# A three-part transformer kernel: the opening without a barrier, rows fetched second, each weight waited for by itself

### What is the reference?

```python
# x: (8, 512, 128) float32
def attn(x, w_q, w_k, w_v, w_o):              # 16 heads of 64, causal
    q, k, v = (einsum('ntc,hdc->nhtd', x, w) for w in (w_q, w_k, w_v))
    a = softmax(mask(q @ k.T / 8))
    return (a @ v).reshape(n, t, 1024) @ w_o
x = x + layernorm(attn(layernorm(x)))
# then two layers of: token shift, local attention (8 heads, window 64, rotary
# positions, normalised q and k), token shift, layernorm, gated feed-forward
x = x + layernorm(ffn_layers(layernorm(x)))
```

### What does the change do?

The barrier and the shared counts of loads go: each load has its semaphore. The DMA order becomes ident, rows of batch 0, w_q, w_k, w_v, causal mask, other rows, w_o, band mask, rope tables; w_v, w_o and the masks land in `xf`. VectorE normalises batch 0's rows. TensorE, ScalarE and VectorE handle the weights in pieces between the first steps of the attention, whose first two slots are written out by hand: the first scores stand ahead of V's second projection, and w_o and the band mask are copied behind the first exponentials. The helper `a_turned`, `a_qk`, `a_scores`, `a_max` and `a_exp` are unchanged; GpSimd sets V's columns of ones behind the first square root.

```diff
-        def barrier(eng, n):
-
-            eng.drain().then_inc(phase, 1)
-            hold(eng, phase, n * 5)
...
+            sp.dma_start(ident[:, :], ident_c).then_inc(s_ident, 16)
             sp.dma_start(x1[:, 0:NT, :], x[0:1]...).then_inc(s_x0, 16)
+            sp.dma_start(raw_q, ...).then_inc(s_q, 16)
+            sp.dma_start(raw_k, ...).then_inc(s_k, 16)
+            sp.dma_start(raw_v, ...).then_inc(s_v, 16)
+            sp.dma_start(raw_causal, causal_c).then_inc(s_causal, 16)
             sp.dma_start(x1[:, NT:BATCH * NT, :], x[1:BATCH]...).then_inc(s_x, 16)
+            sp.dma_start(raw_o, ...).then_inc(s_o, 16)
+            sp.dma_start(raw_band, band_c).then_inc(s_band, 16)
             sp.dma_start(rope[:, 0, :, :, :], ...).then_inc(s_rope, 16)
             sp.dma_start(rope[:, 1, :, :, :], ...).then_inc(s_rope, 16)
-            barrier(sp, 1)
...
+            sp.wait_ge(pre_pe, 4)
             for part in range(PARTS):
                 load(0, part)
...
@@ gpsimd
+            pool.wait_ge(pre_pool, 1)
             first_root(0)
-            first_norm(0, range(NT))
+            for n in range(2):
+                pool.memset(vva[n][0][:, :, :, DK:VROW], 1.0).then_inc(ones_ready, 1)
+                pool.memset(vva[n][1][:, :, :, DK:VROW], 0.0).then_inc(ones_ready, 1)
...
@@ scalar
+            first_weights(0)
+            first_weights(1)
             a_turned(("x", 0))
-            for p in ASLOTS:
+            first_weights(2)
+            first_weights(3)
+            a_qk(0, 0)
+            first_weights(4)
+            first_weights(5)
+            act.wait_ge(s_causal, 16)
+            copy(causal[:, :], raw_causal).then_inc(pre_act, 1)
+            a_qk(0, 1)
+            a_turned(("v", 0, 0))
+            a_exp(0, 0)
+            a_turned(("v", 0, 2))
+            act.wait_ge(s_o, 16)
+            copy(wog[0][:, :, :], raw_o).then_inc(pre_act, 1)
+            act.wait_ge(s_band, 16)
+            copy(band[:, :, :, :], raw_band...).then_inc(pre_act, 1)
+            for p in ASLOTS[2:]:
...
@@ vector
+            dve.wait_ge(s_x0, 16)
             n_at = a_stats(n_step, 0, a_tile(x1, 0), stats0)
             n_at = a_aggregate(n_step, n_at, stats0, mv0)
+            dve.wait_ge(n_rstd, 2)
+            for j in range(NT):
+                dve.tensor_scalar(xh[:, j, :], x1[:, j, :], mv0[:, j, 0:1], rstd0[:, j:j + 1],
+                                  ALU.subtract, ALU.mult).then_inc(xh_ready, 1)
+            first_weights(0)
+            first_weights(1)
             a_turned(("x", 0))
+            first_weights(2)
+            first_weights(3)
+            a_qk(0, 0)
+            first_weights(4)
+            first_weights(5)
+            a_qk(0, 1)
+            a_turned(("v", 0, 0))
+            a_max(0, 0)
+            a_turned(("v", 0, 2))
+            dve.wait_ge(s_x, 16)
+            n_at = a_stats(n_step, n_at, a_tile(x1, 1), stats0)
+            dve.wait_ge(xh_ready, NT)
+            n_at = a_aggregate(n_step, n_at, stats0, mv0)
+            dve.wait_ge(pre_act, 9)
+            low(wog[1][:, :, :], raw_o, wog[0][:, :, :]).then_inc(pre_dve, 1)
             e_at = 0
-            for p in ASLOTS:
+            for p in ASLOTS[2:]:
...
@@ tensor
+            pe.wait_ge(s_ident, 16)
+            pe.wait_ge(s_q, 16)
+            first_weights(0)
+            first_weights(1)
             a_turned(("x", 0))
-            for p in ASLOTS:
+            pe.wait_ge(s_k, 16)
+            first_weights(2)
+            first_weights(3)
+            pe.wait_ge(pre_dve, 2)
+            a_qk(0, 0)
+            pe.wait_ge(s_v, 16)
+            first_weights(4)
+            first_weights(5)
+            pe.wait_ge(pre_dve, 4)
+            a_qk(0, 1)
+            pe.wait_ge(pre_dve, 6)
+            a_turned(("v", 0, 0))
+            a_qk(1, 0)
+            pe.wait_ge(pre_act, 8)
+            a_scores(0, 0)
+            a_turned(("v", 0, 2))
+            for p in ASLOTS[2:]:
```

More of the change, by code:

```diff
@@ L251, in sandwich @@
               for r in range(2)]
-        phase, held = sem("phase"), sem("held")
-        s_qk, s_x0, s_rope = sem("qk_loaded"), sem("x0_loaded"), sem("rope_loaded")
-        s_x, s_const, s_weights, s_out = sem("x_loaded"), sem("const_loaded"), sem("weights_loaded"), sem("out_stored")
+        s_ident, s_x0, s_x, s_rope = sem("ident_loaded"), sem("x0_loaded"), sem("x_loaded"), sem("rope_loaded")
+        s_q, s_k, s_v, s_o = sem("wq_loaded"), sem("wk_loaded"), sem("wv_loaded"), sem("wo_loaded")
+        s_causal, s_band, s_out = sem("causal_loaded"), sem("band_loaded"), sem("out_stored")
         s_lw = sem("layer_weights_loaded")
@@ L295, in sandwich @@
         d_step, d_root, d_normed, d_out = sem("d_step"), sem("d_root"), sem("d_normed"), sem("d_out")
-        def hold(eng, semaphore, value):
-            eng.wait_ge(semaphore, value)
-            eng.sem_inc(held, 1)
-        def barrier(eng, n):
-            eng.drain().then_inc(phase, 1)
-            hold(eng, phase, n * 5)
         def three(pe, acc, left, right, start=True, stop=True):
@@ L321, in sandwich @@
         raw_k = stage[:, H * DK:2 * H * DK].rearrange("p (g c) -> p g c", g=PAIRS)
-        raw_v = sq[:, :].rearrange("p (g c) -> p g c", g=PAIRS)
-        raw_o = qk[0][:, :].rearrange("p (g c) -> p g c", g=PAIRS)
-        raw_causal, raw_band = rot_b[:, 0:P], rot_b[:, P:3 * P]
+        spare = xf[:, 0:BATCH * NT, :].rearrange("p j c -> p (j c)")
+        raw_v = spare[:, 0:H * DK].rearrange("p (g c) -> p g c", g=PAIRS)
+        raw_o = spare[:, H * DK:2 * H * DK].rearrange("p (g c) -> p g c", g=PAIRS)
+        raw_causal, raw_band = spare[:, 2 * H * DK:2 * H * DK + P], spare[:, 2 * H * DK + P:2 * H * DK + 3 * P]
         raw_qkv = stage[:, 0:3 * INNER]
@@ L332, in _ @@
         def _(sp):
[L333 to L339, removed]
+            sp.dma_start(ident[:, :], ident_c).then_inc(s_ident, 16)
             sp.dma_start(x1[:, 0:NT, :], x[0:1].rearrange("b (j p) c -> p (b j) c", p=P)).then_inc(s_x0, 16)
+            sp.dma_start(raw_q, w_q.rearrange("(g a) d c -> (a d) g c", a=2)).then_inc(s_q, 16)
+            sp.dma_start(raw_k, w_k.rearrange("(g a) d c -> (a d) g c", a=2)).then_inc(s_k, 16)
+            sp.dma_start(raw_v, w_v.rearrange("(g a) d c -> (a d) g c", a=2)).then_inc(s_v, 16)
+            sp.dma_start(raw_causal, causal_c).then_inc(s_causal, 16)
             sp.dma_start(x1[:, NT:BATCH * NT, :], x[1:BATCH].rearrange("b (j p) c -> p (b j) c", p=P)).then_inc(s_x, 16)
+            sp.dma_start(raw_o, w_o.rearrange("(g p) c -> p g c", p=P)).then_inc(s_o, 16)
+            sp.dma_start(raw_band, band_c).then_inc(s_band, 16)
             sp.dma_start(rope[:, 0, :, :, :], rope_cos_c.rearrange("(j p) a d -> p j a d", p=P)).then_inc(s_rope, 16)
             sp.dma_start(rope[:, 1, :, :, :], rope_sin_c.rearrange("(j p) a d -> p j a d", p=P)).then_inc(s_rope, 16)
-            barrier(sp, 1)
             def load(l, part):
@@ L451, in _ @@
             pool.memset(mhalf[:, :], -0.5).then_inc(pre_pool, 1)
[L452 to L455, removed]
             def a_root(step, at, m, v, r, root, n):
@@ L707, in copy, with first_weights @@
                 return act.activation(dst, src, ACT.Copy)
-            act.wait_ge(s_qk, 48)
+            act.wait_ge(s_ident, 16)
             copy(ident16[:, :], ident[:, :]).then_inc(pre_act, 1)
[L711 to L716, removed]
-                act.wait_ge(pre_pe, n + 1)
[L718 to L723, removed]
+            def first_weights(n):
+                act.wait_ge(pre_pe, n + 1)
+                if n < 4:
+                    act.activation(wqk[n // 2][0][:, 512 * (n % 2):512 * (n % 2) + 512], bank[n], ACT.Copy,
+                                   scale=DK ** -0.5 if n < 2 else 1.0).then_inc(pre_act, 1)
+                else:
+                    copy(wv[0][:, 512 * (n - 4):512 * (n - 4) + 512], (bank[4], wide[:, 0:T])[n - 4]).then_inc(pre_act, 1)
             def a_exp(q, j):
@@ L942, in feed_slot @@
                         d_norm(b)
+            first_weights(0)
+            first_weights(1)
             a_turned(("x", 0))
-            for p in ASLOTS:
+            first_weights(2)
[12 more added lines that the diff above has]
+            act.wait_ge(s_band, 16)
+            copy(band[:, :, :, :], raw_band.rearrange("p (a n) -> p a n", a=2)[:, :, None, :].to_broadcast([P, 2, LPAIRS, P])).then_inc(pre_act, 1)
+            for p in ASLOTS[2:]:
                 for use in turned_v(p):
@@ L1014, in _, with first_weights @@
         def _(dve):
[L1015 to L1019, removed]
-                here = slice(512 * (n % 2), 512 * (n % 2) + 512)
[L1021 to L1028, removed]
+            def first_weights(n):
+                dve.wait_ge(pre_act, n + 2)
+                here = slice(512 * (n % 2), 512 * (n % 2) + 512)
+                if n < 4:
+                    dve.scalar_tensor_tensor(wqk[n // 2][1][:, here], bank[n], DK ** -0.5 if n < 2 else 1.0,
```

(15 more changed lines are left out.)

### What did one profiled run look like?

How to read it: one execution, slowest core, us unless ns; L and a number is a source line. 1 busy time by engine, 2 the same in 40 slices (tenths; PEclk the granted TensorE clock), 3 DMA queues, 4 the chain that set the end, 5 groups by cost and what they waited for, 6 DMA issues and landing times.

```text
span 1547.8 us, 40438 instructions
## 1 busy us (share of the span) xinstructions
PE 1341.3 (87%) x15456; PEld 1025.9 (66%) x15520; DVE 1121.0 (72%) x2252; ACT 1056.1 (68%) x2301; POOL 1208.6 (78%) x1224
## 2 busy tenths in 40 slices
PE   3899999999999999867888888959779998889686
PEld 2576767666666666656777777747567776777565
DVE  2677777777777777757788788737468888788466
ACT  2687777777777777636667667739457777677487
POOL 2586979797979787977888788937578888888477
PEclk7999999999999999989999999979889999999798
DMA  6487787877777777814444544320024545553301
GB/s 173 86 150 140 138 138 137 137 137 137 137 138 137 137 139 136 154 29 69 102 78 77 79 78 73 80 53 14 1 49 80 75 77 74 82 84 74 63 15 55
DMA packets 502139, 147.57 MB, mean 95 GB/s; under 512 B 481554, under 2 KB 493372, under 8 KB 501948
## 3 DMA queue, kind: packets, MB, share of 16 engines
q1 hardware_dynamic: 498858, 144.20, 52.1%
q10 hardware_dynamic: 3090, 0.78, 0.2%
HBM read 8.40 MB, written 2.10 MB: 7 GB/s over the span
## 4 chain that ended last, share of the span: by engine, by line
POOL 24%; PE 15%; issue 6%; ACT 4%; DMA 4%; DVE 3%; SPq 1%; POOLq 0%; ACTq 0%; DVEq 0%
POOL lparts L568 6%; POOL work L586 5%; DMA lpt<-lparts 4%; POOL work L604 4%; POOL work L574 3%; PE bank L309 2%; PE quad L1563 2%; PE bank L311 2%; PE bank L310 2%; POOL big L643 1%; PE bank L1583 1%; PE bank L1611 1%; PE quad L309 1%; DVE mid L1031 1%; PE quad L310 1%
## 5 line engine op out<-in xcount | busy, mean ns | idle before, releaser
L476 POOL TENSOR_TENSOR parts<-prob,parts 128x1280 f16<-128x1280 f32 x128 | 336.6, 2630 | 94.7 <-ACT parts L707 79.3
L731 ACT ACTIVATE prob<-quad,negmax 128x128 f32<-128x128 f32 (+3 forms) x512 | 242.2, 533 | 58.6 <-DVE negmax L1037 48.7
L1037 DVE TENSOR_REDUCE negmax<-quad 128x2 f32<-128x256 f32 (+3 forms) x256 | 210.5, 822 | 95.3 <-PE quad L1447 94.0
L707 ACT ACTIVATE mid<-bank 128x512 fp32r<-128x512 f32 x192 | 115.3, 601 | 163.3 <-PE bank L311 86.8
L1563 PEld LDWEIGHTS quad<-big 64*128 64x128 f32 x3072 | 176.3, 188 | 27.1 <-issue 27.1
L1444 PE MATMUL quad<-mid 64*128 64x128 f32 (+3 forms) x1536 | 188.4, 350 | 1.1 <-ACT prob L731 0.9
L1563 PE MATMUL quad<-big 64*128 64x128 f32 x3072 | 185.3, 274 | 0.0
L568 POOL TENSOR_TENSOR lparts<-lprob,lparts 128x512 f16<-128x512 f32 x128 | 148.5, 1161 | 25.5 <-ACT lparts L707 25.5
L309 PEld LDWEIGHTS wide<-va_hi,pt 128*128 128x128 f16 x1280 | 116.9, 98 | 61.3 <-DMA pt<-parts 40.1
L1031 DVE TENSOR_TENSOR mid<-bank,mid 128x512 fp32r<-128x512 f32 x192 | 131.9, 687 | 33.1 <-ACT mid L707 30.7
L586 POOL TENSOR_TENSOR work<-work 128x1024 f32<-128x1024 f32 x64 | 152.8, 2388 | 0.2
(11 more groups left out here) (209 smaller groups left out, 3766.1 us busy)
## 6 DMA issues: line engine op xcount, KB each, us to landing
vsh<-lva SPq DMA_DIRECT2D x112, 130.0 KB, 2.4
pt<-parts SPq DMA_TRANSPOSE x128, 5.0
lpt<-lparts SPq DMA_TRANSPOSE x128, 3.1
out<-xf SPq DMA_DIRECT2D x8, 256.0 KB, 2.3
stage<-in_L_ffn_wqkv SPq DMA_DIRECT2D x2, 768.0 KB
hs<-xf SPq DMA_DIRECT2D x10, 127.0 KB
hs<-xf ACTq DMA_DIRECT2D x6, 127.0 KB
stage<-in_L_ffn_w SPq DMA_DIRECT2D x2, 341.0 KB
```

The source lines that it names most:

```text
L476: pool.tensor_tensor(parts[g % 3][:, SCORES:], prob[g % 4][:, :], parts[g % 3][:, 0:SCORES], ALU.subtract).then_inc(p_lo, 1)
L731: ex = act.activation(prob[(2 * q + e) % 4][:, SO[j]:SO[j] + SW[j]], bank[2 * (n % 2) + e][:, 0:SW[j]], ACT.Exp, bias=negmax[:, q % 2, j, ...
L1037: dve.tensor_reduce(negmax[:, q % 2, j, :], two[:, :, 0:SW[j]], AX.X, ALU.max, negate=True).then_inc(s_max, 1)
```

### How fast was the old version?

| what | value |
|---|---|
| median of 3 runs | 1554.22 us (1553.38 to 1554.25) |
| the profiled execution, own time | 1549.64 us |
| its span in the profile | 1547.8 us |
| mean granted clock of TensorE | 0.952 |
| TensorE matmul busy | 1341.3 us, 87% |
| GpSimd busy | 1208.6 us, 78% |
| VectorE busy | 1121.0 us, 72% |
| ScalarE busy | 1056.1 us, 68% |

### What happened to the run time?

The kernel now needs 1.2% less time.

The changed kernel takes 1534.58 us (median, 1533.49 to 1536.05), against 1553.8 us (1550.31 to 1554.25) for the kernel before, measured beside it: a ratio of 0.9882, 95% interval 0.9864 to 0.9899. That is 19.2 us by the medians (18.3 us by the ratio, which is taken over all executions), where 15 us was forecast.

What follows compares the result with a forecast made beforehand. TensorE, busy 189.70 of 200 us mid-attention, was taken to set the pace, so an earlier start counts in full. 14 + 2 + 0 - 1 = 15 us off 1554.22 us gave about 1539 us, range 1533.5 to 1544.5 us.

Steps and rivals of the forecast that it cites:

- That the gain would reach the end in full: Causal attention's loop: TensorE busy 189.70 of 200 us leaves no slack, so the change is worth what it moves the first scores.
- About 14 us won: Opening: batch 0's rows, issued second, land near 5 us, so statistics start earlier than 18.94 us; about 14 us won.
- 2 us: Normalising batch 0's rows: four operations take 1.1 us on VectorE against GpSimd's 3.14 us, plus one hop fewer; 2 us won.
- I call this part even: Normalised rows to first maximum: V projection moved behind the scores wins what 16 K and V weight transposes cost; 0 us.
- Minus 1 us: Behind the first maximum: batch 1's statistics (0.87 us, partly hidden) and w_o's low half precede the second maximum; 1 us lost.
- The way to a slower kernel: TensorE's clock stays at 0.50 for 44 us of the full loop, losing 22 us: 1560 us; chance of slower 0.03.

### Why the time fell, and where the prediction was off by 4 us

**The main cause** is that the statistics and the normalising of the first rows no longer wait for the weights, the masks and a barrier over five engines. They start at 4.54 us instead of 18.94 us: 14.4 us of the 18.9 us that the attention's loop ends sooner in the traces. It takes both halves. Fetching the rows second with the barrier left in place gave a ratio of 1.0004 to before, nothing. A barrier put back into the changed kernel took 1545.87 us, 11.3 us more than the 1534.58 us of the change (some 2.7 us of it because SyncE reaches such a barrier only after issuing all loads). The 6 to 8 us of gain that were left with it are mostly the new order of projections, in the table below. With the rows fetched as late as before, but no barrier, it was 1542.55 us, 8.0 us more.

**That the gain would reach the end in full** was argued from TensorE being busy for 189.70 of 200 us in the loop at full clock. Right: from the loop's first to its last subtraction on GpSimd it was 602.4 us before and 601.4 us after, and the medians differ by 19.2 us. With the barrier put back and with the rows late, the loop's first mark came 11.1 and 8.0 us later than in the changed kernel, and the times were 11.3 and 8.0 us longer.

**"About 14 us won" by the earlier start**: measured 14.4 us. The rows landed 3.3 us after their issue at 1.17 us.

**"2 us" for normalising on VectorE and one hop fewer**: from the start of the statistics to the last normalised tile 5.98 us before, 4.78 us after, so 1.2 us. The four operations took 1.92 us and not 1.1 us: four statistics over the same tiles (0.87 us) were a poor yardstick for them. The hop was read wrongly. The square root stays on GpSimd, so the new path has one change of engine more, from GpSimd back to VectorE; it cost next to nothing (rstd ends at 7.37 us, VectorE starts at 7.40 us).

**"I call this part even"** is the step that failed: one V projection moved behind the scores was to win what the 16 transposes of the K and V weights, now in between, cost, with the 3.67 us that sixteen take on TensorE in view. The way from normalised rows to the first maximum became 5.6 us shorter (15.21 to 9.57 us). Its parts, in us, from the starts of TensorE's rows; the middle column is the changed kernel with the barrier put back, which has the new order of projections and none of the 16 transposes on this way:

| from | to | before | barrier put back | changed |
|---|---|---|---|---|
| transposes of the rows | first Q or K projection | 3.97 | 2.66 | 2.62 |
| first | second Q or K projection | 5.28 | 3.07 | 2.85 |
| second | third Q or K projection | 3.05 | 3.04 | 2.35 |
| third | first maximum | 2.85 | 1.71 | 1.69 |

The transposes cost next to nothing. In the changed kernel the eight of K stand in the first part and the eight of V in the second, and neither part is longer than without them: they stand where TensorE otherwise waits for ScalarE's and VectorE's copies. The first part ran at the slow level of the clock in both kernels, so the eight of K cost nothing. The second ran at the fast level in its latter half, so the eight of V can have cost something, at most 0.5 us (2.85 us against the 2.35 us of the part behind, all of it at the fast level).

The order is worth some 3.5 us at the slow level. V's first projection used to stand in front of Q and K (1.3 us of the first part), and V's second projection with its copies between the first and the second (2.2 us of the second). With V's second projection put back in front of the scores in the changed kernel, the way was 11.94 us, so there it was worth 2.4 us.

The clock makes the rest, some 2 us: about 1.1 us in the last two parts between before and the barrier put back, and 1.0 us between that kernel and the changed one. TensorE's matmuls ran at the slow level on the whole way before, where it had sat idle from about 13 us to 24.98 us; with the barrier put back until about 29 us; and in the changed kernel until about 13 us. A projection's matmul takes 0.40 us at the fast level (2.4 GHz, granted 1.00) and 0.63 us at the slow one (1.2 GHz, granted 0.50), starts 0.24 and 0.43 us apart. This split is an estimate from rows and not a run that changed the clock alone. The attempt at that, idle transposes ahead of the rows in the kernel before, did not hold the clock up and came out no faster (ratio 1.0026), though where it did rise, from 32 to 35 us, a step of 3.05 us took 2.39 us. The Trainium skill (TensorE: Matmul & The Clock Gate, What's actually happening) says that the slow level is the default and activity releases it; the trace agrees, as eight transposes took 1.94 us at 6.5 us and four took 0.60 us at 13.2 us, behind a stretch of work.

**"Minus 1 us" behind the first maximum**: it was minus 3.3 us. From the first maximum to the loop's first subtraction on GpSimd it took 11.65 us before and 14.99 us after. VectorE's 1.19 us for w_o, the statistics, ScalarE's two copies and V's second projection stand there now, and the clock fell to 0.50 from 24 to 30 us, which the step had not counted. This takes back what putting the first scores ahead had won: with V's projection in front again, the first maximum came 2.0 us later, the loop's first mark 0.8 us sooner, and the time was 1535.21 us, the same within its spread. In that kernel the clock stayed at 1.00 from 24 to 34 us, so how much of the 3.3 us is work and how much clock stays open.

The sum in the traces: 14.4 + 1.2 + 5.6 - 3.3, and 1.0 within the loop, is 18.9 us, where 14 + 2 + 0 - 1 was forecast. The time of 1534.58 us lies inside the range of 1533.5 to 1544.5 us, near its low end, and that owes something to luck: the 5.6 us that the "even" part missed were in part made up for by the 2.3 us missed behind the first maximum.

**The way to a slower kernel**, a clock held at 0.50 for 44 us of the loop, did not come: in the changed kernel it was at 0.50 for some 6 us, from 24 to 30 us. (Its price was added up loosely: 1539 + 22 is 1561 us, and 1560 us was given.)

### What carries over to other kernels?

Where a long loop behind an opening is full on one engine, every microsecond of the chain in the opening counted in full here, and the place to look is the chain that the first loop step needs, not the sum of the opening's work. Work that fits where an engine waits anyway costs little: here sixteen transposes moved onto that chain lengthened it by 0.5 us at most. A barrier hides which load matters: here moving the load was worth nothing while the barrier stood and its whole delay, 8.0 us, once it was gone, so make the two changes together and test them as a pair. Reordering within the opening has to be followed to the loop's first steady mark: here a first score 2 us sooner left the loop's first mark and the time where they were, with a difference in the granted clock as part of the reason.

### What did the runs show of the hardware?

The normalising operation (128x128 float32, subtract and multiply by a column) took GpSimd 3.14 us for four and VectorE 1.92 us, a factor of 1.6. The Trainium skill (GPSIMD Engine Reference, Engine selection) calls operations with one input roughly at line rate on GpSimd. For this one, with one input tile and two columns, the trace does not bear that out: GpSimd's cast of 512 columns took 0.61 us, and this operation took 0.79 us for 128.

Filling TensorE's idle time with transposes brought no lasting clock: 0.50 again from 26 us, with 1.00 granted from 32 to 35 us, when TensorE had 0.99 us of work to do, and 0.50 from 36 to 48 us, when it was busy for 11.10 us. The level that was granted did not follow the work of the same microseconds in that run.

The granted clock of a trace's first microseconds is to be read beside the matmuls. In the changed kernel it reads 1.00 from the start, while eight transposes took 1.94 us at 6.5 us and 1.91 us at 10.3 us; four took 0.60 us at 13.2 us.
